# Delta-rule stage of a two-layer vision tower: query-key products over 32 channels with queries masked by parity of the head, other work moved between ScalarE and GpSimd, and the copies and the first scan reordered

## Chip, cores and metric

The kernel runs on one Trainium2 chip, on all 8 of its cores. Each core computes 4 of the 32 images with the same program, and nothing is exchanged between cores. The metric is the device time in microseconds of the slowest core; lower is better.

## What is computed

The reference is a tower of an edge filter and four residual blocks: random-feature attention, a feed-forward product with fp8 rounding, delta-rule attention, and a mixture of 8 experts. The change lies in the delta rule of the second layer (T = 256 tokens, 16 heads of 16 channels), whose core is:

```python
q, k, v = (silu(short_conv(x @ W.T, conv)) for each)       # per image [256 tokens, 256 channels]
beta = sigmoid(x @ Wb.T)
q, k = l2norm(q), l2norm(k)                                 # per head
S = 0
for t in tokens:                                            # per head
    v_new = (v_t - k_t @ S) * beta_t
    S = S + outer(k_t, v_new)
    o_t = (q_t * 16**-0.5) @ S
o = o * rsqrt(mean(o*o) + 1e-6) * o_norm_w
h = h + o @ Wo.T
```

Everything is fp32 here.

## The kernel before, in words

`tower` calls three stages, each an own block of five engine programs (the engines run their lists in order and wait on semaphores): `front` (filter, first layer, short convolutions of the second), `delta_rule` (this change) and `back` (experts). Channels lie on partitions: an image's q or k is `[128, CT=2, T=256]`, with 8 heads of 16 channels in each of the two channel blocks c.

`delta_rule` computes the delta rule in chunks of CH = 32 tokens for the NB = 4 images. Its parts:

- **Preparation for images 2 and 3** (class `GramPath`): `squares`, `head_sums`, `sums_out`, `norm`, `weights`, `turn_kv`, `k_tokens`, `weigh`; then `one_head_*` writes k once for each head into `k_head` (8 copies, all other heads zeroed by a scale out of `head_sum`), `gram` makes the products of keys inside every chunk, and `kk_out` weights them. `store` and `spread` on the SyncE queue carry them through DRAM so that a lane (partition) holds one chunk of one head. `between` says after which slot of the substitution VectorE does each of its steps.
- **Substitution** (`multiply` L1516, `subtract` L1521, 31 steps each): the inverse of a unit triangular 32x32 matrix for each lane. Image 0 is done by VectorE (slots 0 to 30, its y in the PSUM bank pair `p_pair`), image 1 by GpSimd, and images 2 and 3 together by VectorE (slots 31 to 61, y in `p_ab`). The joint pass waits for the loads of its lanes and for `y_in(2)` and `y_in(3)` (L1738), with which ScalarE writes the unit matrices into PSUM. `FIRST_DVE` says after which slots VectorE finishes applied inverses: w after slot 42, v after 44, t after 46 for image 0, and 51, 53, 55 for image 1.
- **Moving the inverses**: `y_out` (ScalarE, L1742) copies y to SBUF, `store` (SyncE, L1538) writes it to DRAM, `place` (SyncE, L1550, four DMAs) reads it back as the diagonal blocks of the cleared tile `inv[n % 2]`. The SyncE queue does store(0), place(0), store(1), place(1) and so on. GpSimd clears both tiles (L1600, L1607), the second in the middle of its substitution.
- **Application** (`apply`, L1862): W (part 0) and V (part 1) of an image multiply the inverse with the keys and values in four parts of 16 fp32 products each (64 PE records for an image's W or V); the even heads' result is copied by ScalarE (`applied_w`, `applied_v`, L1745), the odd heads' added by VectorE (`w_ready`, `v_ready`, L1626), and V is turned to tokens (`turn_v` L1876, copied by VectorE in `v_tokens`, L1638).
- **Scores** (`scores`, L1837): the query-key products, 8 groups for each image (32 in all, numbered m = 0 to 31), each one fp32 matmul of 128 channels and 4 heads x 128 queries = 512 columns (two PE records). The queries come from `q_head` (`q_one_head`, L1725): q copied 8 times for each channel block of an image by ScalarE, each copy with all heads but one zeroed; the tile holds one image, so copies for image n + 1 wait for scores of image n. `qk_out` (L1732) copies a group out of PSUM, `mask` (GpSimd, L1589) applies the causal mask. Groups up to m = ALONE = 4 use the PSUM bank `p_d` alone, later ones alternate between `p_c` and `p_d`; a group waits until the one before in its bank is copied out. `FIRST_PE` and `FIRST_ACT` put W, V and T of images 0 and 1 between groups 15 and 29.
- **Scan** (`scan`: `update` L1903 and L1907, `predict` L1889, `new_state` L1654, `new_u` L1649): for images 0 and 1 together (p = 0), then 2 and 3 (p = 1), 14 alternating steps, each a PE group and a VectorE operation that wait for each other. `BESIDE` lists what PE, ScalarE and VectorE do beside each step: W, V and T of images 2 and 3 beside the first scan, outputs beside the second. `LAST` is the tail.

The order of each engine's work is written out by hand in these lists; nothing plans it.

```python
FIRST_PE = {15: ("W", 0), 17: ("V", 0), 20: ("T", 0), 23: ("W", 1), 25: ("V", 1), 29: ("T", 1)}
BESIDE = ("W20 W21,W22 W23,V20 V21 w2,V22,V23,W30 v2,W31 T2,W32 t2,W33,V30 w3,V31,V32 V33,v3,T3 t3", ...)
if m == ALONE + 1: pe.wait_ge(path.s_sums, NB)
elif m:            pe.wait_ge(s_qk, m - 1 if m > ALONE else m)
```

## Time and profile before

| | us |
|---|---|
| time, median of 3 runs | 622.0 |
| the profiled execution's own time | 622.1 |
| span of its slowest core (core 2) | 620.2 |
| spans of the other cores | 613.7 to 619.4 |
| busy in the span: PE / VectorE / ScalarE / GpSimd | 521.8 / 347.7 / 204.6 / 170.8 |

PE is TensorE (PEld its weight loads), DVE VectorE, ACT ScalarE, POOL GpSimd, SP the queue of SyncE's DMAs. All positions are microseconds from the start of the span of core 2. `front` ends at about 305, `delta_rule` at about 483, `back` at 617.7 with the last addition. A record of PE overlaps its neighbours, so lengths of stretches are read from starts.

### The profile page before, as it was taken

The page shows a single profiled execution, that of the slowest core. Times are in us where ns is not written, and L with a number is a line of the kernel's source. Part 1 is how long each engine was busy: PE and PEld are TensorE (multiplying, and loading weights), DVE is VectorE, ACT ScalarE, POOL GpSimd, SP SyncE. Part 2 cuts the span into 40 slices and gives each one's busy share as a digit, 9 for nine tenths or more (in the row PEclk, how much of TensorE's full clock was granted, in tenths as well). Part 3 has the DMA queues.
Part 4 walks back from the last instruction along what each step waited for, and adds up shares of the span by engine and source line. Part 5 has one row for each costly group of instructions (what it writes and reads, how often), then busy time and mean ns, then how long its engine had stood idle before and what let it go on. Part 6 is the DMA issues. An engine that isn't in the chain of part 4 may idle for free. (4 is left out here: it accounts for less than half of the span.)

```text
span 620.2 us, 9071 instructions; the slowest of 8 cores (613.7 to 620.2 us)
## 1 busy us (share of the span) xinstructions
PE 521.8 (84%) x3640; PEld 387.3 (62%) x3640; DVE 347.7 (56%) x774; ACT 204.6 (33%) x350; POOL 170.8 (28%) x196
## 2 busy tenths in 40 slices
PE   9999978899987797868565578578876999999997
PEld 7775655656655565646441134266765788888885
DVE  6244676764887377477998558525364234343422
ACT  0025215222513431136564877300013222222221
POOL 0200100316126210515279899700000120110100
PEclk9998999999999976987777898779999689999999
DMA  5501001000000000001234250150800000000000
GB/s 165 149 1 52 1 1 53 1 18 2 2 1 18 0 2 0 18 1 51 35 102 88 54 103 1 50 121 4 270 0 2 18 18 17 18 15 4 1 17 18
DMA packets 52443, 23.10 MB, mean 37 GB/s; under 512 B 38943, under 2 KB 50737, under 8 KB 52401
## 3 DMA queue, kind: packets, MB, share of 16 engines
q1 hardware_dynamic: 52180, 22.46, 14.0%
q8 instruction: 29, 0.48, 0.3%
q14 instruction: 13, 0.11, 0.1%
q10 hardware_dynamic: 221, 0.06, 0.0%
HBM read 16.22 MB, written 6.29 MB: 36 GB/s over the span
## 5 line engine op out<-in xcount | busy, mean ns | idle before, releaser
L2251 PE MATMUL m_pH<-lanes_then_lead_in,head_then_expert_weights 128*128 128x256 f32 x256 | 64.0, 396 | 0.0
L2260 PE MATMUL m_pY<-head_then_expert_weights,m_hid 128*128 128x256 f32 x256 | 61.5, 385 | 0.0
L54 POOL TENSOR_TENSOR idle_pool<-idle_pool 1x1 f32<-1x1 f32 x14 | 4.8, 343 | 205.8 <-DVE ln_mv L784 204.2
L2155 DVE SCALAR_TENSOR_TENSOR m_acc<-m_pY,m_gate,m_acc 128x256 f32<-128x256 f32 x56 | 24.5, 479 | 62.2 <-PE m_pY L2260 62.2
L2196 ACT ACTIVATE m_hid<-m_pH,m_bi 128x256 f32<-128x256 f32 x64 | 26.9, 470 | 84.8 <-PE m_pH L2251 84.8
L2251 PEld LDWEIGHTS m_pH<-lanes_then_lead_in,head_then_expert_weights 128*128 128x128 f32 x256 | 49.6, 198 | 8.0 <-issue 1.3
L2260 PEld LDWEIGHTS m_pY<-head_then_expert_weights,m_hid 128*128 128x128 f32 x256 | 49.2, 193 | 6.9
L818 DVE TENSOR_TENSOR att<-p_ab,causal 128x768 f32<-128x768 f32 x32 | 30.4, 951 | 31.0 <-PE p_ab L1200 31.0
L1589 POOL TENSOR_TENSOR d_qk_causal<-d_qk_causal,causal 128x512 f32<-128x512 f32 x32 | 39.4, 1280 | 0.0
L1200 PE MATMUL p_ab<-feats 64*128 64x256 f32 (+1 forms) x256 | 31.7, 369 | 6.7 <-DVE att L818 6.7
L1200 PEld LDWEIGHTS p_ab<-feats 64*128 64x128 f32 x256 | 23.5, 198 | 18.7 <-DVE att L818 9.0
L54 POOL TENSOR_TENSOR m_idle_pool<-m_idle_pool 1x1 f32<-1x1 f32 x4 | 0.7, 184 | 124.0 <-DVE m_mv L382 124.0
L1135 PE MATMUL p_c<-idle_pe 128*128 128x256 f32 x120 | 31.5, 406 | 0.0
L1040 ACT ACTIVATE fsq<-p_ab,sqscale 128x1024 f32<-128x1024 f32 x16 | 17.8, 1115 | 33.6 <-PE p_ab L1181 33.6
L1837 PE MATMUL p_d<-head_then_expert_weights,qkv_of_images 128*128 128x512 f32 x36 | 22.4, 708 | 6.9 <-ACT d_qk_causal L1732 6.6
L1725 ACT ACTIVATE head_then_expert_weights<-qkv_of_images,head_sum 128x256 f32<-128x256 f32 x64 | 26.3, 496 | 0.0
L1135 PE MATMUL p_ab<-idle_pe 128*128 128x256 f32 x96 | 25.9, 432 | 0.0
L1135 PEld LDWEIGHTS p_c<-idle_pe 128*128 128x128 f32 x120 | 22.3, 196 | 4.6 <-issue 0.2
L902 DVE SCALAR_TENSOR_TENSOR yc<-raw,cwh,yc 128x256 f32<-128x256 f32 x54 | 24.1, 514 | 0.0
L1135 PEld LDWEIGHTS p_ab<-idle_pe 128*128 128x128 f32 x96 | 20.5, 218 | 5.7 <-issue 2.4
L1215 PE MATMUL p_c<-att,vv 128*32 128x128 f32 x384 | 15.4, 298 | 9.9 <-DVE att L818 9.8
L1334 PE MATMUL p_pair<-xT,w 128*128 128x256 f32 x96 | 22.9, 388 | 0.9 <-ACT xT L1101 0.7
(280 smaller groups left out, 1059.4 us busy)
## 6 DMA issues: line engine op xcount, KB each, us to landing
head_then_expert_weights<-in_w_in SPq DMA_DIRECT2D x1, 2048.0 KB, 12.5
head_then_expert_weights<-in_w_dn SPq DMA_DIRECT2D x1, 2048.0 KB, 18.0
xin<-in_x SPq DMA_DIRECT2D x12, 132.0 KB
xin<-in_x SPq DMA_DIRECT2D x24, 65.0 KB
scr_lanes_k<-d_kk_of_chunks SPq DMA_DIRECT2D x3, 512.0 KB, 2.7
scr_h<-h SPq DMA_DIRECT2D x4, 256.0 KB, 2.1
lanes_then_lead_in<-scr_lanes_k SPq DMA_DIRECT2D x8, 128.0 KB, 3.7
d_squares<-scr_lanes_k SPq DMA_DIRECT2D x8, 128.0 KB, 3.6
```

Of the source, the lines that this page charges most:

```text
L818: nc.vector.tensor_tensor(att[:, w % 2, :, :], psc[:, :, 0:T + P], causal[:, :].unsqueeze(1).to_broadcast([P, 2, T + P]), ALU.mult).then_i ...
L902: last = nc.vector.scalar_tensor_tensor(yc[:, o, :], raw[:, o, k:k + T], cwh[:, o, k:k + 1], yc[:, o, :], ALU.mult, ALU.add)
L1135: mm(dst, idle_pe[:, T:T + P], idle_pe[:, 0:T], start=True, stop=True)
L1200: last = mm(psc[:, i, cols], feats[rows, 1, PAIR_OF[w], keys], feats[rows, 0, PAIR_OF[w], queries], start=True, stop=True)
L1334: last = mm(pf[:, r % 2, o * T:(o + 1) * T], w1[:, k, (2 * r + o) * P:(2 * r + o + 1) * P], xT3[:, k, :], start=(k == 0), stop=(k == CT - 1))
L1589: TT(heads, heads, causal[:, 0:P].unsqueeze(1).to_broadcast([P, GH, P]), ALU.mult).then_inc(s_mq, 1)
L1725: last = A(q_head[:, c, h, :], q[n][:, c, :], ACT.Copy, scale=head_sum[:, h:h + 1])
L1837: mm(bank_of(m)[:, :], k[n][:, c, half], q_head[:, c, h:h + GH, half], start=True, stop=True).then_inc(s_g, 1)
L2155: last = nc.vector.scalar_tensor_tensor(acc[:, t, :], pY[e % 2][:, t, :], gate[parity][:, t, e:e + 1], (acc if e else h3[parity])[:, t, :] ...
L2196: last = A(hid[:, e % 2, c, :], pH[e % 2][:, c, :], ACT.Gelu_apprx_tanh, bias=bi[:, e, c:c + 1])
L2251: last = mm(pH[e % 2][:, f, :], wi[:, e, c, f * P:(f + 1) * P], xT[parity][:, c, :], start=(c == 0), stop=(c == CT - 1))
L2260: last = mm(pY[e % 2][:, t, :], hid[:, e % 2, c, t * P:(t + 1) * P], wd[:, e, c, :], start=(c == 0), stop=(c == CT - 1))
```

## The change

- `q_one_head` goes. `q_parities(n)` writes q twice (even heads, odd heads) into a tile that holds all four images, with scale `parity`: 8 copies of 512 elements in place of 64 copies of 256, all of them ahead of score group 1.
- A score group is now two heads of one 32-channel row block (r) for both token halves: two fp32 matmuls of 32 channels x 256 columns in place of one of 128 x 512. There are still 32 groups. `qk_out` and `mask` keep their size, with other strides.
- ALONE = 0: from group 1 on the groups alternate between the banks.
- All scores come first; W, V, T of images 0 and 1 follow them, without interleaving (`FIRST`). ScalarE clears the second inverse tile (`clear_second`, one activation of 4096 elements) after its last `qk_out`, before its half of W0; GpSimd's memset L1607 in mid-substitution goes. The copy t of images 0 and 1 moves from VectorE to ScalarE.
- `y_in(3)`, `y_in(2)` come after group 8 (before: after group 7, in the other order); `y_out(0)` after group 24 (before: 9).
- ScalarE makes the one-head copies of k for image 3 before `norm` and `k_tokens` of image 3; VectorE's `between` has kk_out(2) after slot 9 (11), sums_out(3) 10 (13), weights(3) 14 (15), kk_out(3) 16 (20), weigh(3) 18 (17).
- SyncE: store(0), place(0), store(1), place(1), store(2), store(3), place(2), place(3); place(2) waits for all stores.
- First scan: W20 comes beside step 4 in place of step 0, and W, V of images 2 and 3 share steps 4 to 13, two parts at a time.

```diff
-    ALONE = GROUPS // 2
+    ALONE = 0
-    Y_IN, Y_OUT = {2: 1, 3: 2}, {0: 3, 2: 4, 3: 5}
+    Y_IN, Y_OUT = {3: 1, 2: 2}, {0: 3, 2: 4, 3: 5}
+        by_parity = wide[1][:, :].rearrange("p (n c i t) -> p n c i t", n=NB, c=CT, i=2)
+        q_by_parity = [by_parity[:, n, :, :, :] for n in range(NB)]
...
-            c, m = divmod(i, GROUPS // CT)
-            a, g = divmod(m, HB // GH)
-            return c, a, g * GH
+            c, r = divmod(i, QUADS)
+            return c, r, c * HB + 2 * r
-        FIRST_PE = {15: ("W", 0), 17: ("V", 0), 20: ("T", 0), 23: ("W", 1), 25: ("V", 1), 29: ("T", 1)}
-        FIRST_ACT = {15: ("w", 0), 17: ("v", 0), 23: ("w", 1), 25: ("v", 1)}
-        FIRST_DVE = {42: ("w", 0), 44: ("v", 0), 46: ("t", 0), 51: ("w", 1), 53: ("v", 1), 55: ("t", 1)}
+        FIRST = [(what, n) for n in range(2) for what in "WwVvTt"]
+        FIRST_DVE = {42: ("w", 0), 45: ("v", 0), 50: ("w", 1), 53: ("v", 1)}
-        BESIDE = ("W20 W21,W22 W23,V20 V21 w2,V22,V23,W30 v2,W31 T2,W32 t2,W33,V30 w3,V31,V32 V33,v3,T3 t3",
+        BESIDE = (",,,,W20 W21,W22 W23,V20 V21 w2,V22 V23,W30 v2 W31,T2 W32,t2 W33 V30,w3 V31,V32 V33,v3 T3 t3",
...
-            for n in range(NB):
+            for n in range(2):
                 store(n)
+                place(n)
+            for n in range(2, NB):
+                store(n)
+            for n in range(2, NB):
                 place(n)
...
-                if i == STEPS // 2:
-                    pool.wait_ge(path.s_kkp, NB)
-                    nc.gpsimd.memset(inv[1][:, :, :], 0.0).then_inc(s_eye, 1)
...
-                       11: (path.kk_out, dve, 2, kk), 13: (path.sums_out, dve, 3), 15: (path.weights, dve, 3),
-                       17: (path.weigh, dve, 3), 20: (path.kk_out, dve, 3, kk)}
+                       9: (path.kk_out, dve, 2, kk), 10: (path.sums_out, dve, 3), 14: (path.weights, dve, 3),
+                       16: (path.kk_out, dve, 3, kk), 18: (path.weigh, dve, 3)}
...
+            def q_parities(n):
+                for i in range(2):
+                    last = A(q_by_parity[n][:, :, i, :], q[n], ACT.Copy, scale=parity[:, i:i + 1])
                 last.then_inc(s_qh, 1)
+            def clear_second():
+                sc.wait_ge(path.s_kkp, NB)
+                A(inv[1], causal[:, 0:P].unsqueeze(1).to_broadcast([P, MB, P]), ACT.Copy, scale=0.0
+                  ).then_inc(s_clear, 1)
+            def tokens_out(n):
+                sc.wait_ge(s_vTp, n + 1)
+                A(u[:, :, n, :], p_vT[n][:, :].rearrange("p (a c) -> p a c", a=NT), ACT.Copy).then_inc(s_v, 1)
...
+            q_parities(1)
             qk_out(0, 0)
+            path.one_head_scalar(sc, 3, k_head)
             path.norm(sc, 3)
             path.k_tokens(sc, 3)
-            path.one_head_scalar(sc, 3, k_head)
+            q_parities(2)
+            q_parities(3)
             for m in range(1, NB * GROUPS):
+                qk_out(*divmod(m, GROUPS))
+                if m == GROUPS:
+                    y_in(3)
                     y_in(2)
+                if m == 3 * GROUPS:
                     y_out(0)
+            clear_second()
+            for what, n in FIRST:
+                if what == "t":
+                    tokens_out(n)
+                elif what in DO:
+                    DO[what](n)
...
-                mm(bank_of(m)[:, :], k[n][:, c, half], q_head[:, c, h:h + GH, half], start=True, stop=True
-                   ).then_inc(s_g, 1)
+                for a in range(NT):
+                    half = slice(a * P, (a + 1) * P)
+                    last = mm(bank_of(m)[:, a * 2 * P:(a + 1) * 2 * P], k[n][rows, c, half],
+                              q_by_parity[n][rows, c, :, half], start=True, stop=True)
+                last.then_inc(s_g, 1)
...
-                        pe.wait_ge(s_iw, 16 * QUADS * (n + 1))
+                        pe.wait_ge(s_iw[n % 2], 16 * QUADS * (n // 2 + 1))
```

## Rows read from the trace of the kernel before

**Rows 1.** The chain that ended last, in order of time: start, length, what.

```profile
483.10 1.85 PE m_pG L2227 x8
...
491.33 1.73 PE m_pH L2251 x8
```

**Rows 2.** VectorE in order of time, 334 to 392: start, length, what, [idle before].

```profile
334.07 1.29 DVE L245 TENSOR_TENSOR d_kk_of_chunks<-p_ab,g_weight_a 128x512 f32<-128x512 f32 x2 [0.87 <-PE p_ab L289]
...
341.82 0.20 DVE L1521 TENSOR_TENSOR p_pair<-p_pair,d_lane_products 128x31 f32<-128x31 f32 x1
...
348.66 0.22 DVE L1516 TENSOR_TENSOR d_lane_products<-p_ab,d_squares 128x62 f32<-128x62 f32 x1 [6.64 <-ACT p_ab L1738]
...
367.57 0.75 DVE L1626 SCALAR_TENSOR_TENSOR qkv_of_images<-p_pair,parity,qkv_of_images 128x512 f32<-128x512 f32 x1 [6.55 <-ACT qkv_of_images L1745]
...
384.02 0.75 DVE L1626 SCALAR_TENSOR_TENSOR qkv_of_images<-p_pair,parity,qkv_of_images 128x512 f32<-128x512 f32 x1 [1.78 <-ACT qkv_of_images L1745]
...
387.62 0.75 DVE L1626 SCALAR_TENSOR_TENSOR d_kk_of_chunks<-p_pair,parity,d_kk_of_chunks 128x512 f32<-128x512 f32 x1 [0.41 <-ACT d_kk_of_chunks L1745]
...
391.11 0.69 DVE L1638 COPY qkv_of_images<-p_pair 128x512 f32<-128x512 f32 x1 [0.56 <-PE p_pair L1876]
```

**Rows 3.** PE, ScalarE, GpSimd and SyncE in order of time, 315 to 363.

```profile
315.74 2.26 PE L289 MATMUL p_ab<-head_then_expert_weights,qkv_of_images 128*32 128x256 f32 x32
...
325.64 5.00 ACT L180 ACTIVATE head_then_expert_weights<-qkv_of_images,head_sum 128x512 f32<-128x512 f32 x8
...
330.69 3.31 PE L289 MATMUL p_ab<-head_then_expert_weights,qkv_of_images 128*32 128x256 f32 x32 [9.65 <-ACT head_then_expert_weights L180]
...
335.74 1.12 PE L1837 MATMUL p_d<-head_then_expert_weights,qkv_of_images 128*128 128x512 f32 x2 [0.69 <-ACT d_qk_causal L1732]
...
336.90 0.60 ACT L1732 ACTIVATE d_qk_causal<-p_d 128x512 f32<-128x512 f32 x1 [1.22 <-PE p_d L1837]
...
338.12 2.61 SPq L1529 DMA_DIRECT2D d_squares<-scr_lanes_k  x4
...
346.56 1.97 ACT L1738 ACTIVATE p_ab<-lanes_then_lead_in 128x1024 f32<-128x1024 f32 x2
...
356.31 2.17 SPq L1550 DMA_DIRECT2D d_inverse_wide<-scr_lanes_y  x4
...
359.23 39.38 POOL L1589 TENSOR_TENSOR d_qk_causal<-d_qk_causal,causal 128x512 f32<-128x512 f32 x32
...
363.07 2.02 PE L1862 MATMUL p_pair<-d_inverse_wide,g_ak_and_bv 128*32 128x128 f32 x64
```

**Rows 4.** Groups between 305 and 400: line, engine, shapes, count, busy us, mean ns.

```profile
L1725 ACT ACTIVATE head_then_expert_weights<-qkv_of_images,head_sum 128x256 f32<-128x256 f32 x64 | 26.3, 496 | 0.0
...
L1607 POOL MEMSET head_then_expert_weights<- 128x4096 f32 x1 | 3.5, 3515 | 0.0
```

**Rows 5.** ScalarE, SyncE, VectorE and PE in order of time, 396 to 436.

```profile
396.48 1.94 ACT L1742 ACTIVATE d_squares<-p_ab 128x1024 f32<-128x1024 f32 x2 [3.06 <-DVE p_ab L1521]
...
400.25 3.22 SPq L1550 DMA_DIRECT2D d_inverse_wide<-scr_lanes_y  x4
401.44 0.69 DVE L1654 TENSOR_TENSOR d_state<-p_ab,same_head 128x512 f32<-128x512 f32 x1 [4.99 <-PE p_ab L1907]
...
406.15 1.96 PE L1862 MATMUL p_ab<-d_inverse_wide,g_ak_and_bv 128*32 128x128 f32 x32 [4.75 <-DMA d_inverse_wide<-scr_lanes_y]
...
415.55 1.15 PE L1907 MATMUL p_ab<-qkv_of_images,g_k_tok 32*128 32x128 f32 x8 [0.31 <-DVE qkv_of_images L1649]
...
432.96 1.06 PE L1889 MATMUL p_c<-d_state,qkv_of_images 128*32 128x128 f32 x8 [0.78 <-DVE d_state L1654]
...
435.53 1.12 PE L1903 MATMUL p_ab<-d_inverse_wide,g_k_tok 32*128 32x512 f32 x2 [0.92 <-DVE qkv_of_images L1638]
```

**Rows 6.** Two stretches of core 2: us, busy time of PE, PEld, DVE, ACT, POOL; PE's granted clock; DMA.

```profile
402.00:407.00 5.00, 0.85 (x16) 0.82 (x17) 0.13 (x1) 0.00 (x0) 0.00 (x0) 0.50 0.79 189
...
414.00:446.00 32.00, 27.71 (x372) 22.39 (x370) 14.21 (x22) 2.75 (x4) 0.00 (x0) 1.00 0.40 120
```

More of the change, by code:

```diff
@@ L1434, in delta_rule @@
         s_yst = sem("d_lane_y_stored")
-        s_iw = sem("d_inverse_wide_loaded")
+        s_iw = [sem(f"d_inverse_wide{i}_loaded") for i in range(2)]
         s_wvp = sem("d_w_then_v_in_psum")
@@ L1541, in place @@
             def place(n):
-                sp.wait_ge(s_yst, 16 * (n + 1))
-                if n < 2:
-                    sp.wait_ge(s_eye, 5 + n)
+                sp.wait_ge(s_yst, 16 * (n + 1) if n < 2 else 16 * NB)
+                if n == 0:
+                    sp.wait_ge(s_eye, 5)
+                elif n == 1:
+                    sp.wait_ge(s_clear, 1)
                 else:
@@ L1719, in _ @@
             A = nc.scalar.activation
-            def q_one_head(n, c):
-                if n >= 1:
-                    sc.wait_ge(s_g, (n - 1) * GROUPS + (c + 1) * GROUPS // CT)
-                for h in range(HB):
-                    last = A(q_head[:, c, h, :], q[n][:, c, :], ACT.Copy, scale=head_sum[:, h:h + 1])
-                last.then_inc(s_qh, 1)
+            def q_parities(n):
+                for i in range(2):
+                    last = A(q_by_parity[n][:, :, i, :], q[n], ACT.Copy, scale=parity[:, i:i + 1])
+                last.then_inc(s_qh, 1)
+            def clear_second():
[5 more added lines that the diff above has]
+                A(u[:, :, n, :], p_vT[n][:, :].rearrange("p (a c) -> p a c", a=NT), ACT.Copy).then_inc(s_v, 1)
             def qk_out(n, i):
                 m = n * GROUPS + i
-                c, a, h = place_of(i)
+                _, _, h = place_of(i)
                 sc.wait_ge(s_g, m + 1)
-                A(mq[n][:, a, c * HB + h:c * HB + h + GH, :], bank_of(m)[:, :].rearrange("p (h t) -> p h t", h=GH),
+                A(mq[n][:, :, h:h + 2, :], bank_of(m)[:, :].rearrange("p (a i t) -> p a i t", a=NT, i=2),
                   ACT.Copy).then_inc(s_qk, 1)
@@ L1828, in scores @@
                 m = n * GROUPS + i
-                c, a, h = place_of(i)
-                half = slice(a * P, (a + 1) * P)
-                if i % (GROUPS // CT) == 0:
-                    pe.wait_ge(s_qh, CT * n + c + 1)
+                c, r, _ = place_of(i)
+                rows = slice(r * 2 * D, (r + 1) * 2 * D)
+                if i == 0:
+                    pe.wait_ge(s_qh, n + 1)
                 if m == ALONE + 1:
@@ L1993, in _ @@
                 scores(*divmod(m, GROUPS))
-                if m in FIRST_PE:
-                    what, n = FIRST_PE[m]
-                    if what == "T":
-                        turn_v(n)
-                    else:
-                        for part in range(NT * CT):
-                            apply(n, "WV".index(what), part)
+            for what, n in FIRST:
+                if what == "T":
+                    turn_v(n)
+                elif what in "WV":
+                    for part in range(NT * CT):
+                        apply(n, "WV".index(what), part)
             for what, *of in REST:
```

32 lines of the change are left out of this document (10 added, 22 removed).

## The prediction

> **What bounds the kernel now.** I read the chain that ended last first. It begins at 483, where `back` starts, and is PE from there to the end [rows 1]; the change does not touch that stage, which starts earlier or later as a whole. So the question is when `delta_rule` ends. Its engines in order of time show VectorE as the thread through 311 to 397: two substitution passes, one record behind the other. The first ends at 342.02 with one gap of 0.87 (waiting for the gram of image 3), the joint pass starts only at 348.66, after 6.64 idle for ScalarE's `y_in` [rows 2]. After slot 42 (ends 361.02) VectorE waits 6.55, to 367.57, for ScalarE's half of W0; three shorter waits of 1.78, 0.41 and 0.56 follow [rows 2]. The joint pass ends at about 396.45, where `y_out(2)` starts [rows 5]. Then PE, and nothing else, sits still for 4.75 until the copies of image 2's inverse land, since W20 stands before step 1 of the first scan [rows 5]. These three holes, 6.64, 6.55 and 4.75, are what the change can reach. GpSimd's masks are done at 398.6 [rows 3] and are first used in the second scan, behind 435.53: not on the path.
>
> Why ScalarE is late: 64 copies of q cost it 26.3 us [rows 4] between the score copies; `y_in` and W0 are queued behind them.
>
> **Part 1: the gram of image 3, -0.9 on the first pass and 7.7 earlier for the scores.** ScalarE's 8 copies of k for image 3 took 5.00 from 325.64, behind a `norm` that waited for VectorE; PE waited 9.65 for them [rows 3]. Now they need only the gram of image 2, done at 318.0 [rows 3]: 318.0 + 5.0 = 323.0. kk_out(2), two slots earlier, is done by then. The gram takes 3.31 as before, to 326.3 (before: 334.0). kk_out(3) after slot 16 then waits for nothing: the 0.87 goes and the first pass ends at 341.15. What could be late for the joint pass is the lanes' loads: issued at 338.12, 2.8 behind kk_out (which ended 335.36), for 2.61, and 2.7 more to land (as for the place at 400.25, below). VectorE's slot 16 puts kk_out(3) at about 330.6, so the lanes are there by 338.7, hidden by 2.4.
>
> **Part 2: the scores, all in front.** The number of columns is unchanged: 2 matmuls of 256 for one of 512. I take the same PE time for a group, 0.86 at full clock (8 records of 256 columns take 1.73 in `back` [rows 1], a group is four). The lower bound is a quarter of it, if 32-channel matmuls ran four at a time, but the two of a group sit in the same rows; the upper bound is double, the half clock (a rival below). A group in a single bank cycles in 1.81: 1.16 from PE's start to the copy, 0.60 copy, 0.05 back [rows 3]; with two banks that is 0.905 a group, into which PE's 0.86 and ScalarE's 0.60 fit. Image q copies: 8 of 512 at 5.00/8 = 0.62 [rows 3], four of them (2.5) between the k copies and group 1, beside the gram. So copy-out of group 1 ends at 326.3 + 1.76 = 328.1, of group 8 at 328.1 + 7 x 0.905 = 334.4. y_in takes 1.97 [rows 3], to 336.4, under the first pass, which ends at 341.15: the hole of 6.64 goes, the joint pass starts at 341.2. Group 9 leaves at 337.0, group 24 at 350.6, y_out(0) at 351.6 (half of 1.94, [rows 5]), group 25 at 352.2, group 31 at 357.6.
>
> **Part 3: the wait at slot 42 does not go, it moves.** VectorE ends slot 42 at 361.02 - (348.66 - 341.2) = 353.6. It then needs both halves of W0:
> - ScalarE: group 31 at 357.6, then `clear_second`. No ScalarE record has 4096 elements. Four times a y_in is 3.9; from 0.60 for 512 (L1732) and 0.985 for 1024 (half of 1.97), 0.00075 an element more, it is 3.3. GpSimd's memset of the size is 3.5 [rows 4]. I take 3.5: 361.1.
> - PE: y_out(0) at 351.6, store 2.8 (397.45 to 400.25), then 4.9 from the first place issue to landing: 2.17 of issues [rows 3] and the 2.7 that W2 waited behind the last issue (400.25 + 3.22 to 406.15, [rows 5]): 359.3. Scores are over by 357. W0 takes 2.02: 361.3.
>
> Both arrive together; ScalarE's half costs 0.67, so VectorE resumes at 362.1, after 8.5 idle, against 367.57: 5.5 earlier. Behind it, v at slot 45 (three slots, 4.2 us, against V0, copy: 2.8), w of image 1 at 50 and v at 53 are covered: place(1) waits for the clear (361.1 + 4.9 = 366), W1 for V0, T0 and ScalarE's t0, about 368.5, its half ends by 371.3, and slot 50 ends at about 375. So the waits 1.78, 0.41 and 0.56 go, and two copies t of 0.69 [rows 2]. From 367.57 to 396.45 is 28.9; less 2.75 and 1.4 leaves 24.75. The pass ends at 362.1 + 24.75 = 386.85: **9.6 earlier**. GpSimd loses a 3.5 memset and ends its substitution at 355.7, ahead of SyncE's need.
>
> **Part 4: the first scan.** Step 0's state starts 401.44 - 9.6 = 391.85 and ends 392.55. Steps 1 to 3 now run at once. A step at full clock is (432.96 - 415.55)/9 = 1.93 [rows 5]; at half clock PE's part of about 1.1 doubles, 2.8 to 3.0. Here the clock stood at 0.50 [rows 6] and PE now has work; I take 7.2 for three (5.8 to 8.6). Step 4 starts at 399.7, against 415.55 - 9.6 = 405.95: 6.2 gained. place(2) now waits for store(3) too, one y_out (1.0) later: 386.85 + 1.94 + 2.8 + 5.9 = 397.5, still before step 4's products end. Given back: seven parts of W and V more beside steps 4 to 13. A part is 1.96/2 at half clock [rows 5], 0.49 at full; a step leaves PE 0.8 to 0.9 free, so two parts nearly fit: 0.5 in all (0 to 3.4). At the end v3, T3, t3 all hang behind step 13: new_u 1.8 behind its start, then VectorE 0.75, PE 0.85, VectorE 0.7: 4.2 instead of 435.53 - 432.96 = 2.57, so 1.6. **Net 6.2 - 0.5 - 1.6 = 4.1.** The expert weights wait for V3, which is some 50 before `back`: hidden.
>
> **Sum.** 9.6 + 4.1 = 13.7. The profiled execution took 622.1 (span 620.2), 0.1 above the median of 622.0: 622.1 - 13.7 = **608.4**.
>
> **Rivals.**
> 1. *PE stays at its half clock under the scores* (slower side). Scores in one 32-row block use a quarter of the array. A group then costs 2 x 0.86, or 1.71, and PE is the bound: 326.3 + 31 x 1.71 = 379.3, W0 at that clock 4, ScalarE 0.7: VectorE resumes at 384.4 instead of 367.57. That is +16.8 - 4.15 = +12.7 at the pass's end, less 4.1: 630.7. It turns to a loss from about 1.45 a group. Against it: in 414 to 446 PE had little but products of 32 rows or 32 columns and the clock was 1.00 [rows 6]. For it: no row has one row block alone for 30 us. The Trainium skill ("TensorE: Matmul & The Clock Gate", Part 4: PE-mode transpose) says that transposes do not count as busy the way others do, so not all PE work holds the clock alike; of 32-row products no run here shows it yet. 8%.
> 2. *The scan gains nothing.* Half clock through step 4 (-1.4) and each extra part on PE's path (-2.9): 612.5. For: PE's free share of a step is just under two parts. Against: they run while VectorE works. 13%.
> 3. *The score chain is longer*: 1.0 us a group (first groups at half clock, banks out of step): 3 us later at W0, 611.4. 15%.
> 4. *More than forecast*: row blocks overlap and the clock rises in step 1: 604. 6%.
>
> **How the numbers follow.** The forecast has 58%, its own range 605 to 611.5 (clear 3.3 to 3.9, steps 1 to 3 by 1.4, parts). From 602 to 616 it takes in rivals 2 to 4; rival 1 lies above, and with the tails that is the two in ten left out. The measurement tells about 2% from no change: under 609.6 is faster. Three quarters of the forecast's weight and rival 4 give 0.50; rivals 2, 3, most of 1 (630.7 is +1.4%) and the forecast's rest 0.46; a half clock together with a lost scan gain (above 634.4) 0.04.
>
> **What would show it.** Right: no idle of VectorE at the start of the joint pass; one idle of 7 to 10 before its first L1626; group copies 0.9 apart at clock 1.00; W2 after step 4 without a DMA wait; step 0 of the second scan at about 421.8. Wrong: a clock of 0.50 while scores run; score copies 1.7 apart; an idle before the joint pass for the lanes; steps 4 to 13 over 2.1 each.

## The result, and the profile after

The kernel after takes 627.8 us (median of 4), the kernel before 622.0 on the same chip: ratio 1.0107, interval 1.0058 to 1.0157. The forecast was 608.4, the range 602 to 616: wrong in sign and outside the range. The profiled execution took 625.9, its slowest core 6 has a span of 624.1; spans of all cores are 620.3 to 624.1 at granted clocks of 0.863 to 0.871 (before: 0.909 to 0.917). In some executions the cores of a die show a lower granted clock and the time is some per cent longer: times and ratios below leave these out, and e7 and e16, which have no other execution or only one, have no ratio and are read core by core.

Core 6 begins the first slot at 312.67, core 2 of before at 311.00, so 1.67 is to be taken off the positions below. Lines of PE, ScalarE and VectorE, in order of time, in the kernel after (start, length, what, [idle before]):

```profile
325.99 3.64 PE L289 MATMUL p_ab<-head_then_expert_weights,qkv_of_images 128*32 128x256 f32 x32 [1.91 <-ACT head_then_expert_weights L180]
329.56 0.79 PE L1849 MATMUL p_c<-head_then_expert_weights,qkv_of_images 32*128 32x256 f32 x1
329.57 0.79 PE L1849 MATMUL p_d<-head_then_expert_weights,qkv_of_images 32*128 32x256 f32 x1
...
335.07 0.79 PE L1849 MATMUL p_c<-head_then_expert_weights,qkv_of_images 32*128 32x256 f32 x1 [0.19 <-ACT d_qk_causal L1743]
337.17 0.60 ACT L1743 ACTIVATE d_qk_causal<-p_c 128x512 f32<-128x512 f32 x1 [1.67 <-PE p_c L1849]
337.82 1.21 PE L1849 MATMUL p_c<-head_then_expert_weights,qkv_of_images 32*128 32x256 f32 x2 [0.19 <-ACT d_qk_causal L1743]
...
339.93 0.60 ACT L1743 ACTIVATE d_qk_causal<-p_c 128x512 f32<-128x512 f32 x1 [1.66 <-PE p_c L1849]
...
340.98 1.97 ACT L1749 ACTIVATE p_ab<-lanes_then_lead_in 128x1024 f32<-128x1024 f32 x2
...
343.17 0.22 DVE L1517 TENSOR_TENSOR d_lane_products<-p_ab,d_squares 128x62 f32<-128x62 f32 x1 [0.20 <-DVE p_pair L1522]
...
373.15 0.60 ACT L1743 ACTIVATE d_qk_causal<-p_c 128x512 f32<-128x512 f32 x1 [1.53 <-PE p_c L1849]
373.65 3.61 ACT L1732 ACTIVATE head_then_expert_weights<-causal 128x4096 f32<-128x4096 f32 x1
...
377.87 0.75 DVE L1630 SCALAR_TENSOR_TENSOR qkv_of_images<-p_pair,parity,qkv_of_images 128x512 f32<-128x512 f32 x1 [22.33 <-ACT qkv_of_images L1756]
...
402.59 1.94 ACT L1753 ACTIVATE d_squares<-p_ab 128x1024 f32<-128x1024 f32 x2 [5.65 <-DVE p_ab L1522]
...
407.54 0.69 DVE L1658 TENSOR_TENSOR d_state<-p_ab,same_head 128x512 f32<-128x512 f32 x1 [4.98 <-PE p_ab L1920]
...
408.29 1.92 PE L1902 MATMUL p_c<-d_state,qkv_of_images 128*32 128x128 f32 x8 [0.78 <-DVE d_state L1658]
410.97 2.07 PE L1920 MATMUL p_ab<-qkv_of_images,g_k_tok 32*128 32x128 f32 x8 [0.77 <-DVE qkv_of_images L1653]
...
416.52 2.07 PE L1920 MATMUL p_ab<-qkv_of_images,g_k_tok 32*128 32x128 f32 x8 [0.78 <-DVE qkv_of_images L1653]
418.52 1.96 PE L1875 MATMUL p_ab<-d_inverse_wide,g_ak_and_bv 128*32 128x128 f32 x32
...
423.81 1.15 PE L1920 MATMUL p_ab<-qkv_of_images,g_k_tok 32*128 32x128 f32 x8
...
437.74 1.04 PE L1902 MATMUL p_c<-d_state,qkv_of_images 128*32 128x128 f32 x8
441.78 1.12 PE L1916 MATMUL p_ab<-d_inverse_wide,g_k_tok 32*128 32x512 f32 x2 [0.78 <-DVE qkv_of_images L1642]
```

The idle of 6.64 ahead of the joint pass [rows 2] is gone (0.20), as forecast. That at slot 42 is 22.33, where the forecast had 8.5 and the kernel before 6.55 [rows 2]: the scores run until 373. W2 starts at 418.52 with no wait for its DMA; the 4.75 of before [rows 5] is gone. Two views say why both gains went. Stretches of core 6 (busy us and records of PE, PEld, DVE, ACT, POOL; granted clock; DMA share; GB/s):

```profile
329.00:336.00 7.00, 6.13 (x27) 3.85 (x21) 6.69 (x16) 2.17 (x4) 6.22 (x11) 0.50 0.69 151
336.00:343.00 7.00, 6.68 (x23) 4.28 (x20) 6.28 (x21) 4.17 (x7) 6.22 (x10) 0.50 0.64 73
...
357.00:364.00 7.00, 6.67 (x22) 4.64 (x23) 0.00 (x0) 3.77 (x7) 6.92 (x8) 0.50 0.01 2
364.00:371.00 7.00, 6.86 (x23) 4.21 (x19) 0.00 (x0) 3.25 (x6) 7.00 (x7) 0.50 0.78 158
...
419.00:423.00 4.00, 4.00 (x65) 3.65 (x58) 1.01 (x2) 0.00 (x0) 0.00 (x0) 0.50 0.01 4
```

Groups of PE in the same stretch (count, busy us, mean ns):

```profile
L1849 PE MATMUL p_c<-head_then_expert_weights,qkv_of_images 32*128 32x256 f32 x64 | 33.1, 668 | 2.7 <-ACT d_qk_causal L1743 1.8
```

TensorE stays at half clock (0.50, 1.2 GHz) while it is busy for 6.1 to 6.9 us of every 7. The score copies of one bank lie 2.76 apart (337.17, 339.93), and each such period serves two groups, p_c and p_d, whose first products start 0.01 us apart: 1.38 a group where 0.905 was forecast. It is the forecast's own sum for a bank with one term changed: from PE's start to the copy 2.10 (335.07 to 337.17) in place of 1.16, then 0.60 for the copy and 0.05 back, 2.75 for two groups.

Where the time went, from the traces of all eight cores (us, lowest to highest of the cores):

| | first slot to y_out(2) | first state to second scan | second scan to `back` | `back` to the last store |
|---|---|---|---|---|
| before | 85.5 to 87.0 | 32.5 to 34.1 | 47.6 to 49.6 | 130.6 to 134.7 |
| after | 88.8 to 90.3 | 33.5 to 34.3 | 49.1 to 52.2 | 130.6 to 132.1 |
| forecast, from core 2 of before | 75.9 | 30.0 | 47.6 | 134.7 |

The middles of the cores differ by +4.3, +0.9, +1.6 and -0.7, together +6.1, which answers to the ratio (+6.7).

### The profile page after: what moved, and what is told of

Its sections match the earlier page's. It is cut to its first block and busy times, and to the rows that moved or that the text cites. A ratio compares the mean times of both kernels' runs of the same rounds, so it can differ in the third digit from the quotient of the medians.

```text
span 624.1 us, 9139 instructions; the slowest of 8 cores (620.3 to 624.1 us)
## 1 busy us (share of the span) xinstructions
PE 537.9 (86%) x3704; PEld 409.2 (66%) x3704; DVE 346.5 (56%) x772; ACT 189.1 (30%) x297; POOL 167.1 (27%) x195
## 3 DMA queue, kind: packets, MB, share of 16 engines
q1 hardware_dynamic: 52180, 22.46, 14.7%
## 5 line engine op out<-in xcount | busy, mean ns | idle before, releaser
L2263 PE MATMUL m_pH<-lanes_then_lead_in,head_then_expert_weights 128*128 128x256 f32 x256 | 62.5, 388 | 0.0
L54 POOL TENSOR_TENSOR m_idle_pool<-m_idle_pool 1x1 f32<-1x1 f32 x4 | 0.7, 182 | 131.4 <-DVE m_mv L382 131.4
L1849 PE MATMUL p_c<-head_then_expert_weights,qkv_of_images 32*128 32x256 f32 x64 | 33.1, 668 | 2.7 <-ACT d_qk_causal L1743 1.8
L1849 PE MATMUL p_d<-head_then_expert_weights,qkv_of_images 32*128 32x256 f32 x64 | 33.0, 667 | 0.0
L1135 PE MATMUL p_c<-idle_pe 128*128 128x256 f32 x120 | 30.2, 393 | 0.0
L1849 PEld LDWEIGHTS p_c<-head_then_expert_weights,qkv_of_images 32*128 32x128 f32 x64 | 18.5, 318 | 15.2 <-ACT d_qk_causal L1743 13.5
L1334 PE MATMUL p_pair<-xT,w 128*128 128x256 f32 x96 | 24.6, 409 | 0.9 <-ACT xT L1101 0.7
L1181 PE MATMUL p_ab<-qk_then_one_head,omblk 32*128 32x256 f32 x128 | 21.9, 467 | 3.5 <-ACT fexp L1041 3.1
L1168 PE MATMUL p_pair<-gray,band 66*64 66x256 f32 x192 | 24.9, 414 | 0.0
```

Of the source, the lines that this page charges most:

```text
L1135: mm(dst, idle_pe[:, T:T + P], idle_pe[:, 0:T], start=True, stop=True)
L1168: last = mm(pf[j * TR:(j + 1) * TR, f, i * C:(i + 1) * C], band[:, dx, f, :], gray[:, 2 * i + j, dx:dx + C], start=(dx == 0), stop=(dx == 2))
L1181: last = mm(pfe[:, i, k * T:(k + 1) * T], omblk[rows, k, :, :], qkT[rows, 2 * which + k, :], start=True, stop=True)
L1334: last = mm(pf[:, r % 2, o * T:(o + 1) * T], w1[:, k, (2 * r + o) * P:(2 * r + o + 1) * P], xT3[:, k, :], start=(k == 0), stop=(k == CT - 1))
L1849: last = mm(bank_of(m)[:, a * 2 * P:(a + 1) * 2 * P], k[n][rows, c, half], q_by_parity[n][rows, c, :, half], start=True, stop=True)
L2263: last = mm(pH[e % 2][:, f, :], wi[:, e, c, f * P:(f + 1) * P], xT[parity][:, c, :], start=(c == 0), stop=(c == CT - 1))
```

## The experiments

Two theories at the start. R: products over one block of 32 rows don't bring TensorE out of half clock, whatever runs before them. G: the scores enter at half clock and their pauses keep it there, whatever their rows.

**e1: all rows.** Only the rows of the score products change.

```diff
-  k[n][rows, c, half], q_by_parity[n][rows, c, :, half]
+  k[n][:, c, half], q_by_parity[n][:, c, :, half]
```

> The changed kernel, but each score product runs over all 128 channels of its block in place of the 32 of its row block; numbers of records, columns, copies, waits and order are unchanged. The score matrices then hold sums over other heads' channels. Theory R (one 32-row block of the array at work does not bring PE out of its half clock, all 128 rows do): granted clock near 1.00 from the first few groups on, group copies 0.9 to 1.0 apart in the mean, VectorE idle 8 to 11 before its first L1630 in place of 22.3, time 608 to 613. Theory G (the clock was 0.50 when the scores began, and PE's pause of some 0.7 in every 2.75, while it waits for ScalarE's copies, keeps it there, whatever the rows): clock 0.50, and since full-height products cannot run beside each other, 1.7 a group or more: VectorE idle over 30, time over 634.

612.6 and 616.1 us (two runs), ratio 0.9898 [0.9831, 0.9964]; 608 to 613 was expected. Stretches of core 3, and VectorE's first waits there:

```profile
329.00:336.00 7.00, 6.41 (x29) 4.51 (x27) 6.59 (x17) 5.35 (x8) 6.29 (x10) 1.00 0.70 154
336.00:343.00 7.00, 6.34 (x28) 4.83 (x28) 6.11 (x22) 4.68 (x9) 6.21 (x11) 1.00 0.39 30
343.00:350.00 7.00, 7.00 (x33) 5.31 (x32) 6.55 (x14) 4.47 (x8) 6.14 (x12) 1.00 0.01 2
```

```profile
340.74 0.22 DVE L1517 TENSOR_TENSOR d_lane_products<-p_ab,d_squares 128x62 f32<-128x62 f32 x1 [0.20 <-DVE p_pair L1522]
363.65 0.75 DVE L1630 SCALAR_TENSOR_TENSOR qkv_of_images<-p_pair,parity,qkv_of_images 128x512 f32<-128x512 f32 x1 [10.54 <-ACT qkv_of_images L1756]
```

The same columns, banks and copies, with four times the rows, at clock 1.00: VectorE goes on 53.1 us behind the first slot (363.65 - 310.60) where it was 65.2 in the kernel after, after an idle of 10.54 (8 to 11 expected). For R.

**e2: TensorE at full clock ahead of the scores**, by eight products over all rows.

```diff
+  for _ in range(8):
+      mm(banks["c"][:, 0:T], ident[:, :], k[0][:, 0, :], start=True, stop=True)
   for m in range(1, NB * GROUPS):
```

> The changed kernel with 8 additional full-height products of 256 columns (16 records, about 7 us at half clock) between the gram of image 3 and score group 1. Theory R: the clock reaches 1.00 in or just behind them and falls back to 0.50 under the 32-row scores; VectorE's idle before its first L1630 is 22 plus up to 7, less what the clock gives for a few groups: time 628 to 636. Theory G: the scores begin at 1.00 and stay there: idle 10 to 15, time 611 to 617.

629.3 us, ratio 1.0143 [1.0101, 1.0186]. Stretches of core 7:

```profile
329.00:336.00 7.00, 6.13 (x33) 4.55 (x32) 6.59 (x17) 2.17 (x4) 6.29 (x10) 0.99 0.78 161
336.00:343.00 7.00, 7.00 (x23) 4.98 (x21) 4.00 (x15) 4.03 (x6) 6.22 (x11) 0.50 0.25 13
343.00:350.00 7.00, 6.29 (x21) 4.06 (x20) 6.13 (x16) 3.41 (x7) 6.14 (x12) 0.50 0.00 1
```

From 0.99 the clock falls back to 0.50 and stays there through a stretch in which PE never rests. The fall itself comes at 336, at the start of that stretch, and PE had rested for 0.67 and 0.20 us in the three us ahead of it. Such pauses alone don't do it: under the scores of the kernel before, over all rows, the clock was 1.00 with PE busy for less (as in e6, below, with products of 256 columns: 4.99 of 7 us at 1.00 in 336 to 343 of core 0). A stretch of core 2 of before:

```profile
336.00:343.00 7.00, 4.90 (x10) 1.31 (x9) 5.40 (x19) 3.61 (x8) 6.69 (x7) 1.00 0.67 152
```

Together this is against G.

**e5 and e6: the kernel before with the two products of a group over 32 rows, and over all rows.** Groups, copies and masks of both are the change's; the queries keep one head (`q_head`), so that e6 computes the same.

```diff
-  mm(bank_of(m)[:, :], k[n][:, c, half], q_head[:, c, h:h + GH, half], ...)
+  for a in range(NT):
+      mm(bank_of(m)[:, a * 2 * P:(a + 1) * 2 * P], k[n][rows, c, half],      # e6: [:, c, half]
+         q_head[rows, c, 2 * r:2 * r + 2, half], ...)                        # e6: [:, c, ...]
```

> The kernel before with only the score products changed: groups of two heads and both token halves over 32 channels, two products of 256 columns, queries still from the one-head copies, same order and banks. Theory R: the clock stands at 0.50 in stretches where PE has only scores (335 to 362), the W and V of images 0 and 1 between them lift it at times; time 623 to 630. Theory G: clocks as before (1.00 from 334 on), time 620 to 623.

> The control for the run of the kernel before with 32-row products: the same groups, the same two products of 256 columns, the same copies and masks, but each product over all 128 rows. Theory R: clock 1.00 through the scores as in the kernel before, time 619 to 624 us, ratio 0.995 to 1.005. Rival (the new grouping, the two products or the strided copies cost the time, not the rows): 628 to 634 us, as with 32 rows.

e5: 632.3 us, ratio 1.0178 [1.0107, 1.0250], more than the 623 to 630 expected. e6: 621.0 us, ratio 0.9962 [0.9917, 1.0007], as expected. Stretches of e5's core 6, then of e6's core 3:

```profile
336.00:343.00 7.00, 5.44 (x15) 3.54 (x16) 2.41 (x10) 2.62 (x7) 6.53 (x8) 0.50 0.66 79
343.00:350.00 7.00, 5.26 (x14) 2.96 (x13) 0.00 (x0) 5.32 (x11) 6.17 (x11) 0.50 0.02 1
```

```profile
336.00:343.00 7.00, 4.85 (x18) 2.96 (x15) 6.26 (x18) 1.79 (x3) 6.61 (x7) 0.83 0.45 116
343.00:350.00 7.00, 4.46 (x18) 3.33 (x17) 1.04 (x5) 5.19 (x12) 6.29 (x11) 0.90 0.52 42
```

PE is busier in e5 and has the lower clock (e6 has 0.83 and 0.90 here, where 1.00 was expected, and 0.99 or 1.00 in the first stretch on the other seven cores). From the first slot to y_out(2) the cores take 90.9 to 94.9 us in e5 and 85.4 to 87.0 in e6. The rows alone, without anything else of the change, make the kernel before 2.2% slower than with all rows (1.0178 against 0.9962). R again.

**e3: one full-height product in each group**, as the cheap remedy: 128 columns, ahead of the group's own products in the same bank.

```diff
+  mm(bank_of(m)[:, 0:P], ident[:, :], k[n][:, 0, 0:P], start=True, stop=True)
   for a in range(NT):
```

> The kernel after, and in each of the 32 groups one product over all 128 rows and 128 columns (queries of one image by the identity) goes ahead of the two 32-row products, into the same bank, which they overwrite. Theory R (only products over all rows bring TensorE out of half clock, and few of them are enough): granted clock 1.00 through the scores, a group at no more than the 0.9 us of the kernel with all rows everywhere, VectorE's idle time after slot 42 at 9 to 13 us (22.3 in the kernel after), time 610 to 616 us. Rival R2 (the short products over 32 rows are still most of the work, and the clock stays at 0.50 or goes to and fro): a group at 1.4 to 1.8 us, idle time 22 us or more, time 626 to 640.

668.7 us, ratio 1.0725 [1.0528, 1.0922]: neither of the two times expected. PE in order of time, core 6:

```profile
338.24 0.80 PE L1848 MATMUL p_c<-qkv_of_images,ident 128*128 128x128 f32 x2
338.96 2.07 PE L1851 MATMUL p_c<-head_then_expert_weights,qkv_of_images 32*128 32x256 f32 x4
340.96 0.80 PE L1848 MATMUL p_d<-qkv_of_images,ident 128*128 128x128 f32 x2
```

```profile
371.00:378.00 7.00, 7.00 (x17) 4.55 (x17) 0.00 (x0) 1.79 (x3) 6.85 (x6) 0.50 0.00 1
```

The clock (second fence, a stretch of the same core) is 0.50 with PE busy all the time, and a group now costs 2.72 (338.24 to 340.96). A group by itself takes 2.0 of that at half clock; in the kernel after two groups take 2.76 together. So these run side by side there, and a product over all rows between them ends that. 31 groups by 2.72 - 1.38 are 41.5 us, and core 6 takes 131.4 from its first slot to y_out(2), against 89.9 in the kernel after: 41.5. Nor is it the overlap that held the clock down, as it is 0.50 without it too. The Trainium skill ("TensorE: Matmul & The Clock Gate", Part 3: Packing small matmuls) says that products in different row groups of the array run at the same time; the starts 0.01 us apart agree, as neighbouring groups use neighbouring blocks.

**e4: part 4 alone**, in the kernel before: the `BESIDE` text of the change, its order of stores and places, two semaphores for the inverses.

```diff
-  BESIDE = ("W20 W21,W22 W23,V20 V21 w2,...
+  BESIDE = (",,,,W20 W21,W22 W23,V20 V21 w2,V22 V23,...
-  for n in range(NB): store(n); place(n)
+  for n in range(2): store(n); place(n)
+  for n in range(2, NB): store(n)
+  for n in range(2, NB): place(n)
```

> The kernel before with only the first scan and the copies reordered as in the change (stores of images 2 and 3 ahead of their places, W20 beside step 4, two parts beside a step; an own semaphore for each inverse tile). My part 4 alone: PE comes out of its half clock in step 1 or 2, second scan begins 4 earlier, time 617 to 619. Rival: PE stays at 0.50 through step 4 because scan steps leave it waiting, and the clock eats the gain: time 621 to 623, granted clock 0.50 until W2 runs.

620.7 us, ratio 0.9997 [0.9975, 1.0019]: nothing, and next to the rival's 621 to 623. PE on core 0:

```profile
403.72 1.91 PE L1893 MATMUL p_c<-d_state,qkv_of_images 128*32 128x128 f32 x8 [0.78 <-DVE d_state L1658]
406.41 2.07 PE L1911 MATMUL p_ab<-qkv_of_images,g_k_tok 32*128 32x128 f32 x8 [0.77 <-DVE qkv_of_images L1653]
409.26 1.92 PE L1893 MATMUL p_c<-d_state,qkv_of_images 128*32 128x128 f32 x8 [0.78 <-DVE d_state L1658]
```

The steps without work beside them run at half clock, 2.8 us each, as in the kernel after.

**e7: the kernel after with full-height products at the first scan.** `warm(n)` is n products of 256 columns over all rows into a free bank.

```diff
+  pe.wait_ge(s_v, 2); warm(24)
+  pe.wait_ge(s_inv[TOGETHER], 2 * STEPS); warm(8)
   for what, *of in REST:
       ...
   def scan(p, step):
       ...
+      if p == 0 and step < 4:
+          warm(2)
```

> The kernel after, and full-height products of 256 columns that compute nothing needed: 24 when TensorE has done the first applications, 8 when the joint pass has ended, and 2 behind each of the scan's first four instructions groups, where TensorE waits for VectorE. Theory S (half clock ate the scan's gain): granted clock 1.00 from about 400 us on, a predict of the first steps at 1.05 us and an update at 1.15 (1.92 and 2.07 in the kernel after), first step with work beside it 5.5 to 7 us behind the first state (8.98), second scan 2 to 4 us earlier against the first state than in the kernel after (34.24), time 622 to 625 us. Rival (the scan's work beside sets its end, or the clock falls back): second scan 33.5 to 34.5 us behind the first state, time 626 to 629.

The 32 products were far too many: they ran for 15.5 us and started the scan 10 us after y_out(2) instead of 1.2. The scan itself tells. PE on core 6, whose first state starts at 411.94:

```profile
414.95 1.15 PE L1920 MATMUL p_ab<-qkv_of_images,g_k_tok 32*128 32x128 f32 x8
...
417.09 1.06 PE L1902 MATMUL p_c<-d_state,qkv_of_images 128*32 128x128 f32 x8
...
419.14 1.16 PE L1920 MATMUL p_ab<-qkv_of_images,g_k_tok 32*128 32x128 f32 x8
...
423.02 1.15 PE L1920 MATMUL p_ab<-qkv_of_images,g_k_tok 32*128 32x128 f32 x8
```

Step 4 comes 7.2 behind the first state (8.98 in the kernel after), step 6 another 3.88 later (7.29), and the second scan 29.05 or 29.06 behind the first state on all eight cores (33.5 to 34.3). At full clock part 4 works.

**e8: both remedies**, e3's product in each group and e7's fill, was expected at 606 to 612 us and took 674.2, ratio 1.0798 [1.0707, 1.0890]. The score stage fails as in e3 (clock 0.50, 126 to 132 us from the first slot to y_out(2)); the second scan is 29.05 or 29.06 behind the first state on all cores, as in e7.

**e9 to e12: fewer products**, ten (nine in the kernel before) ahead of the scan and one behind each of its first four groups; e9 on the kernel after, e10 on e1, e11 on the kernel before, e12 on e4. In e11 they write over a part of image 2's V.

```diff
+  pe.wait_ge(s_v, 2); warm(10)
   ...
+      if p == 0 and step < 4:
+          warm(1)
```

> The kernel after with ten full-height products of 256 columns between the first applications and the scan (one took 0.53 us at full and 0.98 at half clock in the run with 32, which held the scan up), and one behind each of the scan's first four groups. Theory S: the scan's first products start within 0.5 us of where they do without the fill, the granted clock is 1.00 through the first steps, the second scan starts 28.5 to 30 us behind the first state (34.24 in the kernel after, 29.06 in the run with 32), time 621 to 624 us. Rival (the full clock was an effect of 15 us of fill, and ten don't bring it, or single ones don't hold it): second scan 33 to 34.5 behind, time 626 to 629.

> The kernel after with its score products over all 128 rows (so that the scores hold sums over the channels of other heads as well) and the same ten and four full-height products at the scan. If the half clock in these two stages is the whole of what the prediction missed, the two gains add: 609 to 613 us (608.4 was the prediction), ratio 0.978 to 0.986. If the scan doesn't answer: 614 to 617, ratio 0.987 to 0.992.

> The kernel before with nine such products between the last scores and the scan, and one behind each of the scan's first four groups; the order of copies and scan as before. Here W of the third image waits for its DMA behind the scan's first update (4.75 us of PE idle [the wait for the copy in rows of the chain]). Theory (order and clock both needed): the clock alone gives no more than 2 us, 619 to 622, ratio 0.996 to 1.001. Rival (the clock alone was the bound, the order nothing): 615 to 618, ratio 0.988 to 0.994, as in the run with both.

> The kernel before with the change's order of copies and first scan alone and the same nine and four full-height products. This is part 4 of the prediction at the clock that it took: it had 4.1 us for it. Expected 615.5 to 618.5 us, ratio 0.989 to 0.995, against 620.7 us (ratio 0.9997) with the order alone. If the scan's end is set by the work beside it, 619 to 622.

| | ratio | first state to second scan |
|---|---|---|
| e9, after | 1.0029 [1.0000, 1.0059] | 28.2 to 36.8 |
| e10, all rows | 0.9806 [0.9765, 0.9847] | 28.2 to 31.7 |
| e11, before, order unchanged | 1.0060 [1.0037, 1.0084] | 36.6 to 38.0 |
| e12, before with part 4 | 0.9968 [0.9938, 0.9997] | 29.8 to 33.9 |

Most cores start the scan at full clock (2.02 to 2.05 us from its first product to the first state, 3.4 to 3.8 before), some keep it and some don't: in e9 four cores lie above the 28.5 to 30 expected. e11 shows that the clock alone is worth nothing, or less: W2 waits 5.3 to 6.7 us for its DMA and then runs at half clock (1.96). e12 took 620.5 us, the rival's 619 to 622 and not the 615.5 to 618.5 expected, and shows what comes next in part 4. PE on core 1, and two stretches:

```profile
400.45 1.15 PE L1911 MATMUL p_ab<-qkv_of_images,g_k_tok 32*128 32x128 f32 x8
403.67 1.96 PE L1866 MATMUL p_ab<-d_inverse_wide,g_ak_and_bv 128*32 128x128 f32 x32 [2.06 <-DMA d_inverse_wide<-scr_lanes_y]
```

```profile
392.00:399.00 7.00, 6.47 (x36) 4.37 (x37) 2.06 (x3) 0.85 (x1) 0.00 (x0) 1.00 0.43 158
399.00:406.00 7.00, 4.79 (x52) 3.81 (x50) 1.38 (x2) 0.00 (x0) 0.00 (x0) 0.76 1.14 148
```

With the steps at 1.9 us the scan is at W2 after 10.7 us, and W2 starts 12.8 us behind y_out(2), at 390.91 here, after a wait of 2.06: the copies of image 2's inverse are late again, and the clock goes with the wait.

**e13 to e17: two filling products a group, and masked keys.** e15 is e12 with two products, e17 is e10 with two. e13 is the kernel after with full-height scores that keep their values: ScalarE copies the keys once for each block of 32 rows with a mask, into the memory that the gram of image 3 frees. e14 is e13 with `warm(10)` and `warm(2)`, e16 is e14 with `warm(3)` ahead of the second scan.

```diff
+  def k_two_heads(n, r):
+      A(k_pair[:, n % 2, :, r, :], k[n], ACT.Copy, scale=pair_mask[:, r:r + 1])
-  mm(..., k[n][rows, c, half], q_by_parity[n][rows, c, :, half], ...)
+  mm(..., k_pair[:, n % 2, c, r, half], q_by_parity[n][:, c, :, half], ...)
```

> The kernel after with the reference's values kept and full-height score products: ScalarE copies the keys of an image once for each block of 32 channels, with a mask that clears the other rows (four copies of 128x512 an image, the first image's between gram(3) and the scores), and each product runs over all 128 rows of that copy. Theory R: clock 1.00 through the scores, as with all rows unmasked (ratio 0.9898 there); the copies of the first image put the scores 2.7 us later and the others add some waiting for ScalarE: idle time after slot 42 10 to 16 us, 614 to 620 us, ratio 0.988 to 0.999. Rival (only the number of columns or of records mattered, or ScalarE is now the bound): idle time over 18 us, ratio over 1.002.

> The same with ten full-height products between the first applications and the scan and two behind each of its first four groups (where one didn't hold the clock on every core). Theory S: second scan 28.5 to 29.5 us behind the first state on all cores, time 4 to 5 us below the same kernel without: 609 to 616 us, ratio 0.981 to 0.993.

> The kernel before with the order of copies and first scan of the change, nine full-height products ahead of the scan and two (one in the last such run) behind each of its first four groups. With one, the second scan came 29.8 to 33.9 us behind the first state, core by core. If that spread is the clock falling back within the steps, two hold it: 28.7 to 29.5 on all cores, 616 to 619 us, ratio 0.989 to 0.995. If not, as with one: 619 to 621, ratio 0.995 to 0.999.

> The kernel after with unmasked score products over all 128 rows (scores hold sums over the channels of other heads as well) and ten and eight full-height products at the scan: the prediction's steps at the clock that it took for them. With one product behind each group 0.9806 [0.9765, 0.9847], and the second scan came 28.2 to 31.7 us behind the first state. Expected: 28.7 to 29.5 on all cores, 608 to 613 us, ratio 0.977 to 0.985. If two don't hold the clock either, as with one.

> The kernel with masked keys and the filled first scan, and three more full-height products in the hole of PE ahead of the second scan (1.15 us busy of 3.50 there in the run without). In that run the granted clock was 0.50 to 0.54 in the 7 us behind the second scan's start, and the way from there to the first product of the last stage took 53.7 us on six cores, 52.9 on one, 48.9 on one (49.1 to 52.2 in the kernel after). If the hole is what lets the clock fall: 1.00 in these 7 us, 48 to 51 us, time 611 to 616 us, ratio 0.980 to 0.990. Rival (the fall comes from the first groups of the second scan, as in the first): 0.5 to 0.8 as before, 52 to 54 us, time 614 to 619.

| | us | ratio | first slot to y_out(2) | first state to second scan | second scan to `back` |
|---|---|---|---|---|---|
| e13 | 619.0 | 0.9976 [0.9939, 1.0012] | 80.6 to 85.1 | 32.9 to 34.4 | |
| e14 | 616.4 | 0.9917 [0.9878, 0.9957] | 81.7 to 83.5 | 29.05 or 29.06 | 48.9 to 53.8 |
| e15 | 619.0 | 0.9954 [0.9909, 0.9999] | 85.1 to 86.9 | 29.8 to 31.8 | |
| e17 | 608.8 | 0.9810 [0.9711, 0.9909] | 76.7 to 78.5 | 29.05 to 29.13, one core 31.7 | 48.8 to 50.9 |

e17 is the change at the clock that the forecast took for it, with scores that are not the reference's: 608.8 us. That this is 0.4 from the forecast is in part luck. The first stage is 0.8 to 2.6 longer than its 75.9, the scan on seven cores 0.9 shorter than its 30.0, the way to `back` 1.2 to 3.3 longer than its 47.6 and the last stage 2.7 to 4.1 shorter than its 134.7. e15 lies at the upper end of the time expected for it, with a ratio and a scan above what was expected; its interval overlaps the expected one. In e13 the clock was 1.00 through the scores (336 to 364, core 4), but VectorE's idle at slot 42 was 16.7 there, 0.7 over what was expected (11.2 to 15.7 on the other cores). e14 keeps the reference's values and is the fastest such kernel with an interval, 0.8% faster than the kernel before; by the cores' middles its first column is 82.5, against 78.0 in e1 and 85.6 before, so 4.5 of the 7.6 are lost again; what e14 has beyond e1 in this stage is the masked copies of the keys.

In e14 the way from the second scan to `back` is longer on seven cores than on any of before's. A stretch behind the second scan's start (424.87) on e14's core 4, then one of e16's core 1, whose second scan starts at 427.01:

```profile
424.87:428.37 3.50, 3.50 (x10) 2.44 (x10) 0.00 (x0) 0.00 (x0) 0.00 (x0) 0.50 1.01 336
```

```profile
427.50:431.00 3.50, 3.50 (x40) 2.97 (x40) 0.69 (x1) 0.00 (x0) 0.00 (x0) 1.00 0.99 297
...
448.50:452.00 3.50, 3.50 (x16) 2.87 (x16) 1.22 (x2) 0.95 (x2) 0.00 (x0) 0.50 0.00 0
```

On cores 0 to 3 of e16 the way is 49.6, 50.6, 47.6 and 49.2 us long. With the hole filled the clock is 1.00 in the 7 us behind the second scan's start on cores 0 to 2, where e14 has 0.50 to 0.57; on core 3, whose first scan had taken 31.8, it falls all the same (0.67, then 0.50). So the hole lets the clock fall, but it is not the only thing that does; a second fall some 20 us later stays on core 1. One execution of e16 took 611.5 us; for a ratio that isn't enough.

## Why the prediction was wrong, step by step

**Reading of the kernel before.** The three holes were there, and the change did reach them: 6.64 became 0.20, and the 4.75 for W2's DMA went. What the reading left out is what kept TensorE's clock up under the scores, and that the change could lose it.

**Part 1: right.** Scores start at 329.56, or 327.9 on core 2's scale, against 326.3: the copies of k began 1.25 later than taken and the gram ran 0.3 longer. The gap of 0.87 is gone.

**Part 2: the step that failed.** "I take the same PE time for a group, 0.86 at full clock." It took 1.38 at half clock, with 2.10 in place of 1.16 from PE's start to the copy. e1 isolates the cause (rows alone, 12.2 us where slot 42 ends its wait, and there the copies come 0.95 apart, 327.25 to 356.57 for 31 steps between the groups), e2 rules out that the stage merely entered at half clock, e5 against e6 shows it without the rest of the change. The sentence beside it, that "the two of a group sit in the same rows" and nothing runs four at a time, was true and too narrow: two neighbouring groups sit in different rows, and they overlap. Without that a group would have cost 2.0.

**Part 3: right but for its start.** `clear_second` took 3.61 (3.5), from the end of the idle to the pass's end it was 24.72 (24.75), the joint pass began at 341.5 on core 2's scale (341.2). The idle at slot 42 was 22.33 and not 8.5, through Part 2: 31 groups by 1.38 - 0.905 are 14.7, against 13.8 more. So in place of a pass end 9.6 earlier came one 4.4 later (89.9 from the first slot to y_out(2) on core 6, 85.5 on core 2 of before). With all rows (e1) the idle was 10.54 and VectorE went on at 364.1 on core 2's scale, against 362.1: 2 us of the step were missing even at its own clock.

**Part 4: the second step that failed.** "At half clock PE's part doubles ... I take 7.2 for three" took a mean of both clocks, and the parts of W and V beside the later steps were priced at full clock ("0.5 in all"). The forecast has 7.85 from the first state to step 4 and 22.1 from there to the second scan; measured were 8.98 and 25.26, so 1.1 and 3.2 more. It was half clock until W2 had run (0.50 in 419 to 423): from step 4 to step 6 it took 7.29 (416.52 to 423.81), against 3.88 in e7, and from step 6 to the second scan 17.97 and 17.98. The four steps without W and V beside them did not bring the clock up, and W2's own products then ran at half clock. e4 shows the part alone at zero, e7, e14 and e17 show 29.05 at full clock (forecast 30.0): the gain is real, 5.0 of core 2's 34.1, and the half clock eats it. The end, 4.04 from step 13 to the second scan, was as forecast (4.2). That place(2) lands "still before step 4's products end" held in the change, as slow steps hid it, and at full clock in e14 and e17, where W2 starts 11.5 to 12.2 behind y_out(2) without a wait. In e12, on the kernel before, it failed: landing 12.76 behind y_out(2) where the forecast's sum has 10.65, and W2 waits 2.06; only the forecast's own slower steps, with W2 at 13.9, would have hidden it.

**Rivals.** Rival 1 was the mechanism, at 8%; rival 2 held as well, at 13%, with the right total (4.3 lost, as measured) and one of its two reasons: the larger part was not the extra parts on PE's path at full clock, but half clock in steps 4 and 5. Rival 1's price per group was 1.71 where 1.38 was measured, since it set one group behind the other on PE, and it kept part 4's gain: hence 630.7 against 625.9 for the profiled execution. With 1.38 its own sum is 326.3 + 31 x 1.38 = 369.1, VectorE at 374.2 (5.1 later, as in rival 1, whose terms add up to 4.7) and the end at 620.5; adding back part 4's 4.1 gives 624.6, and the scores' later start 1.6 more, 626.2.

The evidence against rival 1 was a misreading of [rows 6]. In 414 to 446 the products had 32 columns or 32 rows, and the text took the two for one. Most of them were of the first kind: of W and V, 128 rows high. A clock of 1.00 there says nothing about 32-row products. The Trainium skill ("TensorE: Matmul & The Clock Gate", Part 1: The HAM clock gate) has the clock follow how busy PE has been. The hole of 2.06 ahead of W2 in e12 and the one ahead of the second scan in e14 (PE busy for 1.15 of 3.50 us) agree; PE busy for 6.1 to 7.0 of 7 us at 0.50, in the kernel after, e2 and e3, doesn't.

**Behind the scan** the forecast took the rest as unchanged. The last two stretches of the table differ by up to 4 us from core to core in one and the same kernel, so one core's length is no constant; it made up part of the loss here (core 6's last stretch is 130.6, core 2's of before 134.7).

Open: how the copies of the first scan would have to be ordered for a scan at full clock without filling products; no run here tries it.

## What to carry to other kernels

A change that cuts the rows of a matmul saves nothing in columns and can cost the clock: before counting on the old record length, look for a stretch in the profile where products of exactly that height run alone, and tell rows from columns in it. Price a step at both clocks, and ask of each stage what in it kept the clock up and whether the change takes that away; work "beside" a chain may be what keeps the chain fast. When a chain gets faster, compute again when its transfers land.
